# The second batch's last attention layer and last layer of a two-layer decoder: some turns moved, some passes merged or halved, new step tables

**Trace summary.** How to read it: one execution, slowest core, us unless ns; L and a number is a source line. 1 busy time by engine, 2 the same in 40 slices (tenths; PEclk the granted TensorE clock), 3 DMA queues, 4 the chain that set the end, 5 groups by cost and what they waited for, 6 DMA issues and landing times.

```text
span 432.5 us, 7505 instructions
## 1 busy us (share of the span) xinstructions
PE 392.5 (91%) x2879; PEld 207.7 (48%) x2879; DVE 286.1 (66%) x694; ACT 240.4 (56%) x363; POOL 38.7 (9%) x39
## 2 busy tenths in 40 slices
PE   7987977899998999799988889789999999999896
PEld 3664633436785777556655345123333343332445
DVE  4466645842476564565568386997799999855665
ACT  1426553385234334557666743747666655778655
POOL 3930020000000100010002000120000000010020
PEclk9999999999999999999999999899999999999999
DMA  7800000000000001300100000000000000000001
GB/s 236 364 6 15 2 2 0 0 2 0 2 0 7 10 2 37 98 2 14 38 2 3 21 17 14 2 1 3 23 0 14 12 2 0 2 1 2 1 2 49
DMA packets 9128, 10.87 MB, mean 25 GB/s; under 512 B 3819, under 2 KB 8069, under 8 KB 8709
## 3 DMA queue, kind: packets, MB, share of 16 engines
q1 hardware_dynamic: 9093, 10.39, 7.5%
HBM read 7.45 MB, written 0.52 MB: 18 GB/s over the span
## 4 chain that ended last, share of the span: by engine, by line
PE 68%; DVE 16%; ACT 8%; issue 4%; DMA 2%; SPq 1%; POOL 1%; DVEq 0%; ACTq 0%; POOLq 0%
PE one L579 8%; PE one L814 7%; PE pair L560 6%; DVE Mn L1057 5%; PE one L551 4%; PE one L478 3%; PE pair L828 3%; PE one L828 3%; PE one L885 2%; PE one L483 2%; PE one L549 2%; PE one L794 2%; PE one L494 2%; PE pair L483 2%; PE pair L622 2%
## 5 line engine op out<-in xcount | busy, mean ns | idle before, releaser
L1482 ACT ACTIVATE big<-pair 128x1024 f32<-128x1024 f32 (+1 forms) x80 | 79.0, 1021 | 38.6 <-PE pair L560 38.2
L1057 DVE TENSOR_REDUCE Mn<-one 128x1 f32<-128x512 f32 x128 | 80.5, 684 | 13.4 <-PE one L551 13.3
L551 PE MATMUL one<-kw,qst 128*128 128x512 f16 x128 | 42.8, 386 | 6.6 <-DVE Mn L1057 6.0
L579 PE MATMUL one<-big,vst 128*32 128x512 f32 (+1 forms) x320 | 43.5, 616 | 0.7 <-ACT PT L1465 0.6
L560 PE MATMUL pair<-qst,kw 128*128 128x512 f16 x128 | 37.6, 382 | 0.1
L1721 POOL TENSOR_TENSOR rstd<-veps,neghalf 128x4 f32<-128x4 f32 x12 | 12.6, 1054 | 258.8 <-DVE veps L1011 258.8
L1361 DVE TENSOR_TENSOR big<-one,params 128x512 f32<-128x512 f32 x32 | 21.6, 687 | 19.9 <-PE one L868 19.8
L814 PEld LDWEIGHTS one<-params,big 128*128 128x128 f32 x256 | 30.7, 192 | 4.0 <-issue 3.8
L814 PE MATMUL one<-params,big 128*128 128x128 f32 x256 | 31.0, 275 | 0.0
L1346 DVE TENSOR_TENSOR big<-one,big 128x512 f32<-128x512 f32 x24 | 15.5, 687 | 21.7 <-PE one L847 21.7
L551 PEld LDWEIGHTS one<-kw,qst 128*128 128x128 f16 x128 | 12.4, 97 | 33.1 <-DVE Mn L1057 19.5
(11 more groups left out here) (300 smaller groups left out, 754.4 us busy)
## 6 DMA issues: line engine op xcount, KB each, us to landing
kw<-kst SPq DMA_DIRECT2D x64, 32.0 KB, 1.8
params<-par_dram SPq DMA_DIRECT2D x1, 1408.0 KB, 14.4
params<-par_dram SPq DMA_DIRECT2D x1, 1116.0 KB, 10.0
params<-par_dram SPq DMA_DIRECT2D x1, 1024.0 KB, 11.7
params<-par_dram SPq DMA_DIRECT2D x1, 904.0 KB, 6.6
halves<-half_dram SPq DMA_DIRECT2D x1, 800.0 KB, 8.1
params<-par_dram SPq DMA_DIRECT2D x1, 526.0 KB, 15.2
X<-x_dram SPq DMA_DIRECT2D x2, 256.0 KB, 3.1
```

The source lines that it names most:

```text
L551: pe.matmul(t.ap, q, kw[:, j % KR, g], start=True, stop=True).then_inc(t.filled, 1)
L579: mm = pe.matmul(t.ap[32 * g:32 * g + 32], window(vst[0:nk, b, k], 4 * g + s), big[0:nk, 2 * buf + g % 2], start=first, stop=last)
L1057: v.tensor_reduce(dst, src, AX.X, ALU.max).then_inc(t.drained, 1)
L1482: a.activation(big[0:nk, 2 * buf:2 * buf + 2], t.wide[0:nk], ACT.Exp, scale=SCALE).then_inc(t.drained, 1)
```

**Timings so far.**

| | us |
|---|---|
| median of three runs (434.30 to 437.82) | 435.27 |
| the profiled execution, its own time | 434.28 |
| its span in the trace | 432.5 |
| span from 392 to 405: PE busy / ACT busy / DVE busy | 12.29 / 11.84 / 7.77 of 13 |
| span from 405 to 418: PE / ACT / DVE | 11.08 / 5.69 / 8.53 of 13 |
| span from 418 to 433: PE / ACT / DVE | 10.54 / 9.21 / 8.44 of 15 |
| last addition of batch 1 (L1025) ends | 429.70 |

**Reference program.**

```python
def _quantum_transform(hidden, theta, w_real, w_imag):
    imag = w_imag * jnp.sin(theta + hidden * 0.1)
    quantum_phase = jnp.cos(theta) * w_real + jnp.sin(theta) * w_imag
    return hidden + quantum_phase * imag * 0.1
# x = x + relu(_quantum_transform(layernorm(x) @ W1 + b1, ...)) @ W2 + b2, with 512 hidden columns
```

**Patch.** In the last slot (j = 7) of layer 4's batch 1, after score steps 4, 6 and 8, TensorE turns the first three head slots of token blocks 0, 1 and 2; the fourth slot's turn stays behind the last values. The projection of layer 4 and the second product of layer 5 of this batch write their halves to two banks of a pair, and VectorE adds the residual in two halves of 256 columns; the statistics of the norm move into the end of layer 4. In layer 5 of this batch ScalarE no longer copies the first product with its bias to SBUF: VectorE mixes from PSUM, and the bias goes to the Relu. The last slice's mix and Relu are done in halves. The last store is two of 128 KB. The second product of batch 0 gets a bank of its own. Nearly all step tables and some of the filler counts are new. Declarations of semaphores and most tables are left out here.

```diff
@@ ORDER, AWAKE @@
...
-    ("pe", "close"): (3, 0, 0, 0, 2, 0, 0, 1, 0, 1, 0, 1, 2, 3),
+    ("pe", "close"): (3, 0, 5, 1, 0, 0, 0, 1, 0, 0, 2, 0, 0, 2, 1),
...
-    ("dve", "close"): (1, 0, 1, 2, 1, 2, 0, 0, 1, 0, 1, 0, 1, 2, 1, 1),
+    ("dve", "close"): (0, 0, 0, 0, 3, 1, 0, 0, 0, 0, 0, 6, 0, 0, 0, 4),
...
 AWAKE = {
-    ("f1", 0, 0): 1, ("f1", 1, 3): 2, ("kv", 0, 0): 3, ("mT", "b", 5): 5, ("nq", 1, 0): 2, ("on", "b", 0,
-    0): 4, ("onT", "b", 0): 4, ("onT", "e", 1): 5, ("ov", "b", 3): 1, ("ov", "b", 7): 1, ("pT", 0, 1): 1,
-    ("stk", "d", 1, 0): 2, ("stq", "b", 1, 0): 2, ("xT", 0, 0): 24, ("xT", 0, 1): 4, ("xT", 1, 0): 2, ("xT",
-    4, 0): 1, ("xT", 5, 1): 19
+    ("f1", 1, 3): 2, ("kv", 0, 0): 3, ("mT", "b", 5): 5, ("nq", 0, 0): 1, ("on", "b", 0, 0): 4, ("onT", "e",
+    1): 5, ("ov", "b", 7): 1, ("pT", 0, 1): 1, ("stk", "d", 1, 0): 2, ("stq", "b", 1, 0): 1, ("xT", 0, 0):
+    24, ("xT", 0, 1): 4, ("xT", 1, 0): 2, ("xT", 4, 0): 1, ("xT", 5, 1): 19
 }
@@ helpers and rings @@
+        def half_tile(t, h):
+
+            return t.wide[:, h, 0:256]
+
-        TAIL = (2, 3, 4, 5, 0, 1)
+        TAIL = (2, 3, 4, 5, 0, 1, 2, 3, 4, 5, 8, 1)
+        TURN_AT = (4, 6, 8)
@@ TensorE, heads(b).half @@
                     for m in late:
                         max_tile("e", *m)
+                    if j == B * SL - 1 and n in TURN_AT:
+                        c = TURN_AT.index(n)
+                        t = claim(pe, ("on", "e", b, c), TAIL)
+                        for s in range(SL - 1):
+                            if c == 0:
+                                ready(("ov", "e", b * SL + s))
+                            pe.transpose(t.ap[:, s * 128:(s + 1) * 128], oT[:, b, s, c * 128:(c + 1) * 128], ident)
@@ TensorE, begin(5, b) @@
-                    t = claim(pe, ("y", 5, b), ring[b])
+                    t = claim(pe, ("y", 5, b), (9,) if b == 0 else ring[b])
                     for j in range(NJ):
-                        pe.wait_ge(act_ready, b * NJ + j + 1)
+                        pe.wait_ge(act_ready[b], j + 1)
                         for c in range(NC):
-
-                            mm = pe.matmul(t.ap[:, c * 128:(c + 1) * 128], PT[:, NJ * b + j, c * 128:(c + 1) * 128],
-                                           par_of("f_w2")[:, j * 128:(j + 1) * 128], start=(j == 0 and c == 0),
+                            if b == 0:
+                                o = t.ap[:, c * 128:(c + 1) * 128]
+                            else:
+                                o = half_tile(t, c // 2)[:, (c % 2) * 128:(c % 2) * 128 + 128]
+                                if j == NJ - 1 and c == 2:
+                                    mm.then_inc(half_filled, 1)
+                                    pe.wait_ge(act_ready[b], j + 2)
+                            mm = pe.matmul(o, PT[:, NJ * b + j, c * 128:(c + 1) * 128],
+                                           par_of("f_w2")[:, j * 128:(j + 1) * 128],
+                                           start=(j == 0 and (c == 0 or (b == 1 and c == 2))),
                                            stop=(j == NJ - 1), skip_group_check=True)
                     mm.then_inc(t.filled, 1)
@@ TensorE, end(l, b) @@
-                        t = claim(pe, ("on", tag, b, c), ring[b])
+                        turned_ahead = (l, b) == (4, 1) and c < len(TURN_AT)
+                        t = tiles[("on", tag, b, c)] if turned_ahead else claim(pe, ("on", tag, b, c), ring[b])
                         if c == 0:
                             for s in range(SL):
                                 ready(("ov", tag, b * SL + s))
-                        for s in range(SL):
+                        for s in range(SL - 1 if turned_ahead else 0, SL):
                             mm = pe.transpose(t.ap[:, s * 128:(s + 1) * 128], oT[:, b, s, c * 128:(c + 1) * 128], ident)
...
-                    token_major(("y", l, b), b, onT[:, b], par_of("b_wp") if tag == "b" else par_of("e_wo"))
+                    if (l, b) == (4, 1):
+                        t = claim(pe, ("y", l, b), ring[b])
+                        for c in range(NC):
+                            mm = pe.matmul(half_tile(t, c // 2)[:, (c % 2) * 128:(c % 2) * 128 + 128],
+                                           onT[:, b, c * 128:(c + 1) * 128], par_of("e_wo"), start=True, stop=True)
+                            if c == 1:
+                                mm.then_inc(half_projected, 1)
+                        mm.then_inc(t.filled, 1)
+                    else:
+                        token_major(("y", l, b), b, onT[:, b], par_of("b_wp") if tag == "b" else par_of("e_wo"))
@@ VectorE, statistics @@
-                residual_there(dve, l, b)
-                for c in range(NC):
-                    ins = v.bn_stats(bn[:, b, c], X[:, b, c])
-                link(ins)
+                if (l, b) != (5, 1):
+                    residual_there(dve, l, b)
+                    for c in range(NC):
+                        ins = v.bn_stats(bn[:, b, c], X[:, b, c])
+                    link(ins)
@@ VectorE @@
+            def residual_halves(l, b, first_ready, first_there, biased):
+                t = tiles[("y", l, b)]
+                dve.wait_ge(bias_ready[b], biased)
+                for h in range(2):
+                    if h:
+                        full(("y", l, b))
+                    else:
+                        dve.wait_ge(first_ready, 1)
+                    q = slice(256 * h, 256 * h + 256)
+                    v.tensor_tensor(flat(X[:, b])[:, q], half_tile(t, h), flat(R[:, b])[:, q],
+                                    ALU.add).then_inc(t.drained if h else first_there, 1)
@@ VectorE, begin(5, b) @@
+                            ready(("f1", b, j))
+                        else:
+                            dve.wait_ge(turned, j + 1)
                         if j:
...
+                    def mix_half(j, h):
+                        q = slice(256 * h, 256 * h + 256)
+                        t = tiles[("f1", b, j)]
+                        dve.wait_ge(sine_ready, b * NJ + j + 1)
+                        v.scalar_tensor_tensor(out=PT[:, NJ * b + j, q], in0=wrapped(b, j)[:, q], scalar=amp[:, j:j + 1],
+                                               in1=t.ap[:, q], op0=ALU.mult,
+                                               op1=ALU.add).then_inc(t.drained if h else half_mixed, 1)
+
                     def mix(j):
                         dve.wait_ge(sine_ready, b * NJ + j + 1)
+                        t = tiles[("f1", b, j)]
                         v.scalar_tensor_tensor(out=PT[:, NJ * b + j], in0=wrapped(b, j), scalar=amp[:, j:j + 1],
-                                               in1=PT[:, NJ * b + j], op0=ALU.mult, op1=ALU.add).then_inc(mix_ready, 1)
+                                               in1=PT[:, j] if b == 0 else t.ap, op0=ALU.mult,
+                                               op1=ALU.add).then_inc(mix_ready if b == 0 else t.drained, 1)
 
...
-                        mix(NJ - 1)
+                        mix_half(NJ - 1, 0)
+                        mix_half(NJ - 1, 1)
                         yield
                     yield
                     yield
-                    residual(5, b, 4)
+                    if b == 0:
+                        residual(5, b, 4)
+                    else:
+                        residual_halves(5, b, half_filled, half_added, 4)
@@ VectorE, end(l, b) @@
-                        if c % 2:
+                        if c % 2 or (l, b) == (4, 1):
                             yield
...
-                    residual(l, b, {"b": 2, "e": 3}[tag])
+                    if (l, b) == (4, 1):
+                        residual_halves(l, b, half_projected, half_there, 3)
+                        for c in range(NC):
+                            if c == 0:
+                                dve.wait_ge(half_there, 1)
+                            if c == 2:
+                                residual_there(dve, l + 1, b)
+                            ins = v.bn_stats(bn[:, b, c], X[:, b, c])
+                        link(ins)
+                    else:
+                        residual(l, b, {"b": 2, "e": 3}[tag])
@@ ScalarE, begin(5, b) @@
-                        act.wait_ge(mix_ready, b * NJ + j + 1)
-                        a.activation(PT[:, NJ * b + j], PT[:, NJ * b + j], ACT.Relu).then_inc(act_ready, 1)
+                        if b == 0:
+                            act.wait_ge(mix_ready, j + 1)
+                            a.activation(PT[:, j], PT[:, j], ACT.Relu).then_inc(act_ready[b], 1)
+                        else:
+                            ready(("f1", b, j))
+                            a.activation(PT[:, NJ * b + j], PT[:, NJ * b + j], ACT.Relu,
+                                         bias=par_of("f_b1")[:, j:j + 1]).then_inc(act_ready[b], 1)
 
                     for j in range(NJ):
                         if b == 1:
                             t = full(("f1", b, j))
```

(60 more changed lines are left out.)

**Forecast.** The second batch's end was taken as a serial chain, one engine at a time. Gains of 0.4 + 0.35 + 0.9 + 0.45 = 2.1 us gave 433.2 from 435.3; with 0.6 for tables, 432.6 us, between 428.0 and 437.0.

**After the run.** New time over old: 0.9949, so faster.

Over 20 executions of each kernel the ratio of after to before is 0.9949, 95% interval 0.9929 to 0.9969; the medians are 435.06 us after and 436.38 us before. By that ratio the change is worth about 2.2 us; the medians alone differ by 1.3. The profiled execution of the changed kernel is all the same longer than that of the kernel before, 434.1 us of span against 432.5: single executions of either kernel differ by four to six us, mostly by how long TensorE's clock was granted at its lower level, 1.2 instead of 2.4 GHz, and in this one it was low for a while early on.

What follows compares the result with a forecast made beforehand.

Steps and rivals of the forecast that it cites:

- Turning ahead: Layer 4, behind the last head slot's copy: VectorE paces; its first division starts after one turn instead of four, gaining about 0.4 us.
- the way to a slower end: Nine turns between last scores wait for held banks, starving exponentials, while tables misplace work: near 440 us; over 1% slower 0.11.
- Halved addition of layer 4: Residual of layer 4: the 0.69 us addition becomes two, the first under the product's second half; gain about 0.35 us.
- Layer 5's copies: Last layer's four slices: ScalarE loses four 0.69 us copies, but VectorE becomes pacer; gain about 0.9 us, not 2.8.
- Last addition and store: End of the last layer: the 0.69 us addition in halves gains 0.35 us, a smaller last store perhaps 0.1.
- Step tables of the earlier stages: New tables touch every stage; gain 0.6 us expected, as fewer filler matmuls stand in TensorE's queue.

**Why the prediction was right, and where its steps were off.**

The forecast was 432.6 us from 435.3, 2.7 us less; measured were 2.2 us less (ratio 0.9949, 0.9929 to 0.9969), 435.06 us against 436.38 in the medians. The direction and the place of the gain were right; the sizes of several terms were not.

**Main cause.** The shorter serial tail of batch 1, from the last score steps of layer 4 to the store, makes the gain. With the tail's edits and the two tables that order them alone, under the old tables of all earlier stages, the trace gained 2.1 us between 285 us, the last norm of layer 4, and the end; the whole change gained 2.15 us between the exponentials of layer 4's slot 5 and the end. The earlier tables and filler counts alone left the time within its noise (ratio 1.0011, 0.9981 to 1.0041) and shortened their trace by some 0.3 us behind 289 us. That rests on traces aligned at full clock, and on executions compared at equal granted clock (2.0 to 2.2 us for the tail alone). The plain times of the tail alone don't show it: ratio 0.999, 0.9957 to 1.0023.

**Turning ahead, forecast 0.4 us.** Nine of the sixteen turns of the heads moved ahead, between the last score steps. The step said that VectorE's four divisions pace this part, so that one turn less ahead of the first of them is all that counts. For the divisions that held: 0.39 us gained, and with only one block turned ahead the last division stood as close behind the copy as with three. The step left out two things. The nine turns took 0.42 us out of the last score steps, as the kernel with all turns put behind the last values showed (its copy of the last slot came at 408.41 instead of 408.83); the prediction had that only as the way to a slower end. And they gave back 0.29 us in turning the heads back: TensorE's five fillers stood in front of that work and now end earlier; with only one block turned ahead the fillers came later again, and the copy of the heads turned back followed the last division by 0.77 us instead of 0.42. The net is 0.2 us (0.39 + 0.29 - 0.49), half of what was forecast.

**Halved addition of layer 4, forecast 0.35 us.** The first half was to run under the second half of the projection. Measured 0.39 us with the statistics behind it.

**Layer 5's copies, forecast 0.9 us.** The step said that not ScalarE's four copies count, 2.8 us in sum, but what VectorE leaves of them. Measured 0.72 us. With the copies put back into the changed kernel it took 2.0 us more: there ScalarE ran without a gap for 8.9 us, with the copies and also three Relus of batch 0, which the new tables put between the slices. Without the copies ScalarE has room for these Relus: moving them out again shortened the stretch by only 0.35 us, and VectorE began a slice every 1.73 us. No run had the copies without the Relus in the new kernel, so how the 2.0 us divide between them is argued, not shown. So the pacer was named rightly; how much the copies cost depends on what else stands on ScalarE.

**The power on GpSimd, not forecast: 0.44 us.** The old tables ran two mixes of batch 0 on VectorE while GpSimd raised the variances to the power -0.5; it took 1.45 us instead of 1.02, and the normalisation waits for it. The new tables run those mixes later. Put back at the old place in the changed kernel, they made it 1.45 us again. The Trainium skill, "SBUF — State Buffer", section "Who interferes with whom", says that a VectorE instruction with two inputs in SBUF contends with a GpSimd one that reads SBUF, that the ports they share are an exclusive lock, and that the order of issue decides which of the two is blocked. By that rule the power waits for the rest of the mix ahead of it. The trace agrees: these mixes read two tiles of SBUF, the power began 0.17 us after one of 0.75 us, so up to 0.58 us of it were left, and it lost 0.43.

**Last addition and store, forecast 0.35 and 0.1 us.** Both were halved. Measured 0.17 and 0.3: together right, each mis-sized. The pair of additions of 256 columns takes 0.80 us where one of 512 took 0.69, and its first half starts only some 0.3 us before the last products end (430.79 against 431.13 us), so less is hidden.

**Step tables of the earlier stages, forecast 0.6 us, as fewer fillers stand in TensorE's queue.** Some 0.3 us behind 289 us by the trace of the tables alone; its time doesn't resolve that. Ahead of it they lost 0.97 us between 184 and 235 us and, at full clock, returned 0.99 by 285. No run changed the fillers alone, so that reason isn't shown.

So the sum came out near partly by luck: the missed power (0.44) and the larger store stood against a turn worth half and tables worth half.

**What stayed open.** Whether the change alters how often the clock falls. Executions of all kernels, with old and new filler counts, had such stretches; but of 54 executions of the kernel before 14 had a mean granted clock of 0.979 to 0.983 and took 437.8 to 440.1 us, and of the 20 of the changed kernel none was below 0.988. So part of the difference of the plain averages may be fewer low stretches, which no run separates from the shorter work. Also, the changed kernel's profiled execution began 1.0 us later with its first product, as its 24 fillers took 8.15 us instead of 6.81 from the same start. The new tables don't make that: with batch 0's late work moved, which alters nothing ahead of the tail, the 24 fillers took 6.64 us.

**What to carry to other kernels.**

In a serial tail, find the pacer of each stretch from the distance between its repeated steps, not from its busy share: an instruction taken from an engine that doesn't pace the stretch returns only what the pacer leaves, but it makes room there for other work. Price work that is moved forward at its new place too, between the scores here, and look at what stands behind it in the same engine's queue, fillers included. Where a change is worth half a per cent and the clock moves single executions by more, align the same instructions of two traces and read where their difference steps.

**What the hardware showed beyond the forecast.**

VectorE and GpSimd held each other up in both directions. In the changed kernel batch 0's last two mixes, elsewhere 0.75 us each, ran beside GpSimd's addition, elsewhere 1.09 us:

```profile
418.31 0.75 DVE L1341 SCALAR_TENSOR_TENSOR PT<-Osb,tv,PT 128x512 f32<-128x512 f32 x1
...
418.48 1.53 POOL L1811 TENSOR_TENSOR R<-X,params 128x512 f32<-128x512 f32 x1 [1.23 <-DVE xn L1051]
...
418.98 1.58 DVE L1341 SCALAR_TENSOR_TENSOR PT<-vtok,tv,PT 128x512 f32<-128x512 f32 x1
```

The addition began 0.17 us after the first of these mixes and took 0.44 us longer than elsewhere, as the power did. The last mix, behind the addition, took 0.83 us longer and ended 0.55 us after it; that lay off the path, as the first slice wasn't ready.

TensorE's clock fell to 1.2 GHz while TensorE was mostly busy. In the changed kernel and in that with the tail alone it was granted at 0.72 and 0.77 from 78 to 90 us, after 12 us in which TensorE was busy 8.5 us, and each time some 2.1 us were lost; in the kernel before the same window had the full clock after 8.4 busy us of 12. With all turns put behind the last values it fell at the last slot (0.66 from 409 to 414 us) after 4 us in which TensorE was busy 2.75 us; with one block turned ahead it stayed at 1.00 after 2.83 busy us of 4. The Trainium skill, "TensorE: Matmul & The Clock Gate", section "What's actually happening", ties the clock to TensorE's recent activity and names the two levels; these rows show both levels, but twice two almost equal stretches ended on different ones, so from the busy time alone the fall can't be told ahead.
